# An autoencoder kernel: tile 1's x in three transfers, w in two, and the end of the last tile's y stored by 124 and by 4 rows

**Profiler page.** How to read it: one execution, slowest core, us unless ns; L and a number is a source line. 1 busy time by engine, 2 the same in 40 slices (tenths; PEclk the granted TensorE clock), 3 DMA queues, 4 the chain that set the end, 5 groups by cost and what they waited for, 6 DMA issues and landing times.

```text
span 209.1 us, 5478 instructions
## 1 busy us (share of the span) xinstructions
PE 177.8 (85%) x2272; PEld 129.5 (62%) x2272; DVE 101.8 (49%) x166; ACT 87.2 (42%) x100; POOL 2.1 (1%) x12
## 2 busy tenths in 40 slices
PE   6858569999999999999999999999999999666000
PEld 5757467777677767777767777677767777311000
DVE  0556537566645674467645765466655666000000
ACT  2323200154435543454435543455334633599300
POOL 4000000000000000000000000000000000000000
PEclk9999979999999999999999999999999999999755
DMA  6999999999999999999999999999999999299996
GB/s 232 393 425 452 426 444 420 417 440 390 435 404 310 425 427 431 429 421 434 429 450 407 428 425 425 452 417 431 424 437 421 429 439 408 96 451 396 448 405 298
DMA packets 5732, 85.06 MB, mean 407 GB/s; under 512 B 600, under 2 KB 600, under 8 KB 1368
## 3 DMA queue, kind: packets, MB, share of 16 engines
q1 hardware_dynamic: 3408, 43.10, 49.6%
q10 hardware_dynamic: 2312, 41.79, 46.9%
HBM read 43.10 MB, written 41.79 MB: 406 GB/s over the span
## 4 chain that ended last, share of the span: by engine, by line
PE 72%; DMA 11%; ACT 6%; SPq 2%; issue 1%; ACTq 0%
PE work_ps L337 37%; PE logit_ps L363 17%; PE work_ps L344 17%; DMA x_sb<-in_r_x_dram 11%; ACT y_sb L209 6%; SPq L137 1%; PE work_ps L352 1%; SPq L148 0%; SPq L146 0%; ACT h_sb L222 0%; ACTq L189 0%; ACTq L248 0%; ACTq L221 0%
## 5 line engine op out<-in xcount | busy, mean ns | idle before, releaser
L267 DVE COPY turned<-work_ps 128x512 f32<-128x512 f32 x150 | 94.1, 683 | 74.2 <-PE work_ps L337 74.2
L209 ACT ACTIVATE y_sb<-logit_ps 128x1024 f32<-128x1024 f32 x74 | 72.1, 1029 | 75.9 <-PE logit_ps L363 75.9
L337 PEld LDWEIGHTS work_ps<-ident,x_sb 128*128 128x128 f32 x640 | 79.4, 196 | 33.8 <-issue 25.6
L337 PE MATMUL work_ps<-ident,x_sb 128*128 128x128 f32 x640 | 91.0, 292 | 7.3 <-DMA x_sb<-in_r_x_dram 7.3
L363 PE MATMUL logit_ps<-w_cols,h_sb 32*128 32x512 f32 x296 | 42.2, 639 | 3.1 <-ACT y_sb L209 3.1
L344 PE MATMUL work_ps<-turned,w_sb 128*32 128x128 f32 x1280 | 43.2, 276 | 1.4 <-DMA w_sb<-in_L_rec_w_dram 0.9
L344 PEld LDWEIGHTS work_ps<-turned,w_sb 128*32 128x32 f32 x1280 | 32.5, 109 | 11.0 <-ACT h_sb L222 5.3
L363 PEld LDWEIGHTS logit_ps<-w_cols,h_sb 32*128 32x128 f32 x296 | 11.6, 182 | 11.9 <-issue 6.8
L197 ACT COPY turned<-work_ps 128x512 f32<-128x512 f32 x10 | 5.9, 587 | 13.4 <-PE work_ps L337 13.4
L222 ACT ACTIVATE h_sb<-work_ps,bias 128x128 f32<-128x128 f32 x8 | 2.9, 367 | 16.3 <-PE work_ps L352 16.3
L209 ACT ACTIVATE y_sb<-work_ps 128x1024 f32<-128x1024 f32 x6 | 6.0, 1089 | 0.0
(11 more groups left out here) (11 smaller groups left out, 1.9 us busy)
## 6 DMA issues: line engine op xcount, KB each, us to landing
out_dram<-y_sb ACTq DMA_DIRECT2D x8, 3072.0 KB, 17.6
x_sb<-in_r_x_dram SPq DMA_DIRECT2D x7, 3072.0 KB, 22.1
out_dram<-y_sb ACTq DMA_DIRECT2D x8, 2029.0 KB, 18.8
x_sb<-in_r_x_dram SPq DMA_DIRECT2D x7, 2029.0 KB, 22.4
x_sb<-in_r_x_dram SPq DMA_DIRECT2D x4, 1024.0 KB, 9.2
w_sb<-in_L_rec_w_dram SPq DMA_DIRECT2D x1, 1024.0 KB, 9.5
x_sb<-in_r_x_dram SPq DMA_DIRECT2D x1, 1005.0 KB, 16.6
w_sb<-in_L_rec_w_dram SPq DMA_DIRECT2D x1, 256.0 KB, 11.3
```

Source lines behind the costliest of these rows:

```text
L209: nc.scalar.activation(cols[:, e * per:(e + 1) * per, :], logits[:, e * per * BANK:(e + 1) * per * BANK].rearrange("p (g v) -> p g v", v=B ...
L267: nc.vector.tensor_copy(turned[:, slot, :], bank[:, :]).then_inc(round_copied, 1)
L337: ins = nc.tensor.transpose(bank[:, j * P:(j + 1) * P], blocks[:, m, :], ident[:, :])
```

**Starting point.**

| | us |
|---|---|
| three runs | 210.47, 212.0, 211.1; median 211.1 |
| the profiled execution | 210.87, span 209.1 |
| TensorE busy (matmuls) | 177.8 (85%) |
| VectorE busy | 101.8 (49%) |
| ScalarE busy | 87.2 (42%) |
| moved by DMA | 43.10 MB read, 41.79 MB written, 406 GB/s over the span |
| mean granted clock of TensorE | 0.959 |

**Computes.**

```python
# r_x: (1024, 10202) float32, mostly zeros; w: (10202, 32); b: (32,)
h = jax.nn.sigmoid(x @ w + b)
y_pred = jax.nn.sigmoid(h @ w.T)     # (1024, 10202) float32
```

**Change tried.** Tile 1's x comes in three transfers instead of two: chunk 0, chunks 1 and 2, chunks 3 and 4. TensorE waits for each before the first chunk that it holds. The first four chunks of w come in two transfers of two chunks, the second behind x's third chunk of tile 0. The last store of the last tile leaves out the last 960 columns (9242 to 10201); SyncE's queue stores them in two transfers, rows 0 to 123 and rows 124 to 127, once the last sigmoid is done. Tile 1 no longer counts on the semaphores of the later loads, so the counts that the loop waits for fall by one on odd tiles.

```diff
--- before.py
+++ after.py
@@ -4,6 +4,7 @@
 
 
 def rec_autoencoder(nc: bass.Bass, x: bass.AP, w: bass.AP, b: bass.AP, y: bass.AP):
+
 
 
 
@@ -37,6 +38,10 @@
     EARLY = ROUNDS // 2
     WARM = 16
     MOVES = [0, 3]
+    SECOND = [slice(0, 1), slice(1, 3), slice(3, 5)]
+    W_FIRST = 2
+    STRIP = 960
+    STRIP_ROWS = [slice(0, 124), slice(124, P)]
     LATE = 2
     assert D == 32 and BLOCKS % (ROUND * CHUNK_ROUNDS) == 0 and TILES % 2 == 0 and TILES >= 4
     assert CHUNKS == 5
@@ -88,6 +93,7 @@
         logit_ps = pb("logit_ps", [P, G * BANK])
 
         w_loaded = sem("w_loaded")
+        w_more_loaded = sem("w_more_loaded")
         w_end_loaded = sem("w_end_loaded")
         w_end_trimmed = sem("w_end_trimmed")
         w_cols_ready = sem("w_cols_ready")
@@ -99,6 +105,7 @@
         pool_step = sem("pool_step")
 
         x_first = [sem(f"x_first{i}") for i in range(CHUNKS)]
+        x_second = [sem(f"x_second{i}") for i in range(len(SECOND))]
         x_loaded = [sem(f"x_loaded{i}") for i in range(2 * len(MOVES))]
         round_turned = sem("round_turned")
         round_copied = sem("round_copied")
@@ -109,8 +116,10 @@
         h_ready = sem("h_ready")
         logits_ready = sem("logits_ready")
         probs_ready = sem("probs_ready")
+        strip_stored = sem("strip_stored")
         stored = [sem(f"stored{i}") for i in range(2 * len(MOVES))]
 
+        w_part = w_sb[:, 0:CHUNKS - 1, :, :].rearrange("p c m d -> p c (m d)")
         w_rows = w[0:(CHUNKS - 1) * CHUNK, :].rearrange("(c p m) d -> p c (m d)", c=CHUNKS - 1, p=P)
         w_end_rows = w[chunk_cols(CHUNKS - 1), :].rearrange("(p m) d -> p (m d)", p=P)
 
@@ -143,19 +152,27 @@
 
             load_first(0)
             load_first(1)
-            sp.dma_start(w_sb[:, 0:CHUNKS - 1, :, :].rearrange("p c m d -> p c (m d)"), w_rows).then_inc(w_loaded, 16)
+            sp.dma_start(w_part[:, 0:W_FIRST, :], w_rows[:, 0:W_FIRST, :]).then_inc(w_loaded, 16)
             load_first(2)
+            sp.dma_start(w_part[:, W_FIRST:, :], w_rows[:, W_FIRST:, :]).then_inc(w_more_loaded, 16)
             sp.dma_start(w_sb[:, CHUNKS - 1, :, :].rearrange("p m d -> p (m d)"), w_end_rows
                          ).then_inc(w_end_loaded, 16)
             load_first(3)
             load_first(4)
-            for k in range(len(MOVES)):
-                load(1, 1, k)
+            for k, chunks in enumerate(SECOND):
+                cols = slice(chunks.start * CHUNK, min(V, chunks.stop * CHUNK))
+                sp.dma_start(x_sb[:, 1, cols], x_tiles[1, :, cols]).then_inc(x_second[k], 16)
             with sp.Fori(0, (TILES - 2) // 2) as i:
                 for e in range(2):
                     tile_step(2 * i + e, e)
+
+            end = slice(V - STRIP, V)
+            sp.wait_ge(probs_ready, EVACS * CHUNKS * TILES)
+            for rows in STRIP_ROWS:
+                sp.dma_start(y_tiles[TILES - 1, rows, end], y_sb[rows, (TILES - 1) % 2, end]).then_inc(strip_stored, 16)
             for each in stored:
                 sp.wait_ge(each, 16 * TILES // 2)
+            sp.wait_ge(strip_stored, 16 * len(STRIP_ROWS))
 
         @block.gpsimd
         def _(pool):
@@ -185,8 +202,11 @@
 
                 for k in range(len(MOVES)):
                     if c + 1 == move_stop(k):
+                        cols = move_cols(k)
+                        if isinstance(t, int) and (t, c) == (TILES - 1, CHUNKS - 1):
+                            cols = slice(cols.start, V - STRIP)
                         act.wait_ge(probs_ready, EVACS * (CHUNKS * t + c + 1))
-                        act.dma_start(y_tiles[t, :, move_cols(k)], y_sb[:, parity, move_cols(k)]
+                        act.dma_start(y_tiles[t, :, cols], y_sb[:, parity, cols]
                                       ).then_inc(stored[parity * len(MOVES) + k], 16)
 
             def copy_round(r):
@@ -293,6 +313,7 @@
                     dve.wait_ge(bias_loaded, 16)
                     nc.vector.transpose(bias[:, :], bias_rows[:, :]).then_inc(bias_ready, 1)
                 if r == 4 * CHUNK_ROUNDS - 2:
+                    dve.wait_ge(w_more_loaded, 16)
                     w_columns(2, 4)
             dve.wait_ge(w_end_loaded, 16)
             w_columns(4, 5)
@@ -320,6 +341,10 @@
 
                 if early(t):
                     pe.wait_ge(x_first[c], 16)
+                elif isinstance(t, int) and t == 1:
+                    for k, chunks in enumerate(SECOND):
+                        if c == chunks.start:
+                            pe.wait_ge(x_second[k], 16)
                 elif c in MOVES:
                     pe.wait_ge(x_loaded[parity * len(MOVES) + MOVES.index(c)], 16 * use)
                 blocks = x_sb[:, parity, chunk_cols(c)].rearrange("r (p m) -> r m p", p=P)
@@ -388,12 +413,14 @@
                 turn(0, 0, None, c, False)
                 if c == 1:
                     pe.wait_ge(w_loaded, 16)
+                if c == W_FIRST + 1:
+                    pe.wait_ge(w_more_loaded, 16)
                 if c >= 1:
                     add(0, 0, c - 1)
             pe.wait_ge(w_end_trimmed, 2)
             pe.wait_ge(consts_ready, 1)
             for c in range(CHUNKS):
-                chunk_step(1, 1, 1, c, False)
+                chunk_step(1, 1, None, c, False)
                 if c >= LATE:
                     pe.wait_ge(w_cols_ready, c - LATE + 1)
                     decode(0, 0, c - LATE, c == LATE)
@@ -402,7 +429,7 @@
                 for e in range(2):
                     t = 2 * i + 2 + e
                     for c in range(CHUNKS):
-                        chunk_step(t, e, i + 1 + e, c, True)
+                        chunk_step(t, e, i + 1, c, True)
                         if c >= LATE:
                             decode(t - 1, 1 - e, c - LATE, False)
             last = (TILES - 1) % 2
```

**Estimate beforehand.** Bounds: TensorE waiting for x in the opening, DMA engines saturated from 65 to 160 us. A 4 to 4.5 us lead closes 4.2 us of DMA idle, giving 207; with the doubtful strip, 207.8 us, range 205.8 to 210.8.

**After the run.** Run time went up by 0.94%.

| | median us | runs | ratio to before, 95% interval |
|---|---|---|---|
| before | 211.1 | 210.47 to 212.0 | |
| changed | 213.35 | 211.88 to 213.92 | 1.0094 (1.0051 to 1.0136) |

The kernel became slower by 2.25 us, about 1%. The ratio is estimated from the single runs and so differs a little from the quotient of the medians. The profiled execution took 213.35 us, its span is 211.6 us (before: 210.87 and 209.1).

The account below looks back on a forecast made before the run.

Parts of the forecast that it names:

- The step on the strip: Last store's 0.49 MB on four of sixteen engines: 4.6 us against 1.15 evenly, up to 3.5 us back; 6 in 10.
- The discount for uneven engines: At the end: the strip's cost of up to 3.5 us would be partly hidden by uneven DMA engines.
- strongest way to a slower time: The strip's four engines are late and end the kernel late, and full buffers stall mid-way: about 213.5 us.
- The rule for the number of engines: On the strip: 124 rows use the largest divisor up to 16, which is 4 engines; no row showed it.
- The step on the opening: Tile 1's first chunk lands 4.9 us earlier; TensorE starts at about 24.7 instead of 28.14, gaining 4 to 4.5 us.
- mostly avoids the slow group: Tile 1's first 16 transposes, 3.63 us where later groups take 2.2, would mostly be avoided; 1.4 us of the gain.
- The step from TensorE's lead to the end: End stores issue as much earlier, closing the DMA engines' 4.2 us idle between 175 and 185 us; about 4 us.
- The step on w: In tile 0: splitting w removes small waits that the end of tile 0 hides.

**Why the prediction was wrong.**

**What decided it.** The forecast was 207.8 us, the measured time 213.35. The cause is the strip: the last 960 columns of y, stored by 124 and by 4 rows, lay on four of the sixteen DMA engines, and those went on alone for about 5 us. The semaphore events in the trace count them: a store that all engines carry raises its semaphore 16 times as its bytes land, read here as one landing for each engine, and the strip's two transfers together raise theirs only eight times. With the strip put back into one store the kernel took 209.35 us, 4.0 us less; with the strip kept but cut into 112 and 16 rows 209.72 us, 3.6 us less; the strip alone in the kernel before took 216.87 us against 210.93. The rest of the change made the kernel faster by 1.6 us, 0.9933 of before (0.9905 to 0.9961).

The shape of the end tells it in the trace. The first two lines are stretches of the kernel before, the last is one of the changed kernel (the last two numbers are the DMA share and GB/s):

```profile
203.00:205.00 2.00, 0.00 (x0) 0.00 (x0) 0.00 (x0) 0.00 (x0) 0.00 (x0) 0.50 0.91 390
205.00:208.00 3.00, 0.00 (x0) 0.00 (x0) 0.00 (x0) 0.00 (x0) 0.00 (x0) 0.50 0.82 352
```

```profile
205.00:210.00 5.00, 0.00 (x0) 0.00 (x0) 0.00 (x0) 0.00 (x0) 0.00 (x0) 0.50 0.22 74
```

In the kernel before, the share stays near 1 and then drops, as the last store is dealt evenly. In the changed kernel it leaves a shelf, whose height gives the engines that are busy: 0.22 x 16 = 3.5, so four with short pauses.

**The step on the strip: seen, and mis-sized. This is the step that failed.** The prediction named this mechanism and gave it 6 in 10, with up to 3.5 us back, but then put the likeliest time only 0.8 us over its sum without it. Weighted by its own chance the strip should have had 2 us, and taken as likelier than not its whole price. The price itself was also too low. It took 26.6 GB/s an engine from the saturated stretch; while the four engines worked alone they moved 74 GB/s together, 18.5 each, on rows of 3840 bytes. At that rate the strip's 0.49 MB take 6.6 us and not 4.6. The other engines have 1.15 us less to do, so against an even end the price is 5.5 us and not 3.5, an estimate.

The discount for uneven engines was right in kind. Without the strip one engine lands its share of the last store 3.5 us after the first, and the strip's time runs beside that; in the kernel before, all sixteen land within 0.7 us. So the strip cost 4.0 us in the one and 5.9 us in the other. For the profiled runs of the first pair the terms add up: 5.5 us, and 1.3 us for a later store of tile 6 (179.34 against 178.00 us), less the 3.5 - 0.7 = 2.8 us that were lost already without the strip, make 4.0; the spans are 211.6 and 207.5 us.

The prediction's "strongest way to a slower time" had 213.5 us, which is where the kernel came out, but that number was met by luck: it asked for a stall by full buffers in the middle as well, and there was none, as TensorE was busy for all of 65 to 160 us in the changed kernel:

```profile
65.00:160.00 95.00, 95.00 (x1244) 68.84 (x1243) 56.37 (x95) 44.53 (x49) 0.00 (x0) 1.00 1.01 429
```

The rule for the number of engines held. The Trainium skill, "DMA: Bandwidth & Descriptors", section "Why a DMA increments its semaphore by 16 and not by 1", states that a transfer uses the largest number of engines up to 16 that divides its slowest dimension, here the rows: 4 for 124 rows and 4 for 4. The trace agrees: eight landings for the two transfers, and a shelf of 0.22. The rule gives 16 for 112 and for 16 rows, and 15 for 120 rows with 8 for 8 rows. The traces agree there too, with 32 and with 23 = 15 + 8 landings, and both kernels took 209.72 us, within 0.4 us of the kernel with no strip.

**The step on the opening: right in kind.** The forecast was that tile 1's first chunk would land early enough for TensorE to start near 24.7 us instead of 28.14. With tile 1's x in three transfers alone it started at 24.44 us, held by VectorE's memset and no longer by x. In the changed kernel it was 26.55, because TensorE waited in another place: 2.72 us for the fourth chunk of tile 0, at the end of which the granted clock was 0.50 of full speed, the 1.2 GHz level, and 16 transposes took 3.63 us. So "mostly avoids the slow group" failed for that run: the slow group was moved from tile 1 to tile 0.

**The step from TensorE's lead to the end: mis-sized.** The forecast let the whole lead, about 4 us, arrive at the end by closing the DMA engines' idle time of 4.2 us between 175 and 185 us. The lead did arrive there: without the strip the store of tile 6's first three chunks was issued at 178.00 us instead of 182.34, 4.3 us earlier. The time fell by 1.6. The idle time didn't close either. Without the strip, 5 x 0.24 + 5 x 0.06 = 1.5 us of it are left, as the traffic ahead of it also ended earlier (the first engine landed the store before at 176.3 us instead of 178.1):

```profile
175.00:180.00 5.00, 2.96 (x30) 0.95 (x18) 0.29 (x1) 3.35 (x6) 0.00 (x0) 1.00 0.76 318
180.00:185.00 5.00, 3.42 (x24) 0.96 (x24) 0.00 (x0) 5.00 (x7) 0.00 (x0) 1.00 0.94 400
```

Most engines gained the whole lead: the first one landed the last store at 203.58 us instead of 207.93. But the last one landed it at 207.04 us instead of 208.63, only 1.6 us earlier, and it ends the kernel. The share shows it too: without the strip it is 1.01 from 200 to 203 us, and then 0.09 for three microseconds (0.09 x 16 = 1.4 engines). The mean share had hidden that the idle time wasn't the same for all engines. It shows in the kernel before:

```profile
178.00:179.00 1.00, 1.00 (x27) 0.48 (x23) 0.00 (x0) 0.34 (x1) 0.00 (x0) 1.00 0.47 195
179.00:180.00 1.00, 0.60 (x24) 0.33 (x13) 0.29 (x1) 1.00 (x2) 0.00 (x0) 1.00 0.28 98
180.00:181.00 1.00, 0.35 (x4) 0.31 (x8) 0.00 (x0) 0.60 (x1) 0.00 (x0) 1.00 0.08 32
```

Half of the engines were out of work at 178 us, but some worked on to 180 and beyond. The idle time let the late ones catch up: the store that landed around it, from 178.1 us on, spans 5.8 us from its first to its last engine, and each of the four stores behind it at most 0.7. Without the strip the store ahead spans 6.1 us and the four behind it 3.3 to 3.5: where the idle time is shorter, an engine that is late stays late to the end. No run made the engines even, so this is read from the traces and not shown by an experiment, and why an engine falls behind stays open. The lead also wasn't the limit any more. In the run with 112 and 16 rows the store of tile 6's first three chunks was issued at 179.47 us, 1.5 us later than without the strip, and in the run with 120 and 8 rows at 177.36, 0.6 us earlier; the spans are 207.6 and 207.9 us, against 207.5.

**The step on w: right in the time, not in the waits.** That the split of w brings no visible time was forecast: the two kernels without the strip, with and without it, took 209.35 and 210.05 us, with overlapping intervals. But the forecast had it remove small waits. It shortens the wait for tile 0's third chunk from 1.41 to 0.64 us and adds one for the fourth, behind the second half of w. All five profiled kernels with w split have that wait, 1.28 to 2.75 us long, and none of the three with w whole. This is the line of the kernel with a strip of 480 columns:

```profile
16.53 2.22 PE L362 MATMUL work_ps<-ident,x_sb 128*128 128x128 f32 x16 [1.29 <-DMA x_sb<-in_r_x_dram]
```

With waits of 1.29 and 1.28 us tile 1 starts at 24.49 and 24.31 us, about as early as with w whole (24.44); with 2.68 to 2.75 us it starts at 25.18 to 26.66 us.

**What to carry to other kernels.**

A transfer that ends a kernel is priced by its most loaded DMA engine and not by its bytes over the whole rate: look first at over how many engines its rows are dealt, and cut rows into counts that use all or nearly all of them (112 and 16, or 120 and 8, cost at most 0.4 us here; 124 and 4 cost 4.0). Idle time of the DMA engines in the mean share is an upper bound of what an earlier start can give back, as it is spread unevenly (here 4.2 us of it, and 1.6 us came back); read how it begins and how the last stretch falls off, in steps of 1 us. Where a mechanism is judged likelier than not and priced, its price belongs in the sum.

**What the runs showed that was not expected.**

- On the strip, with rows of 3840 bytes, an engine moved about 21 GB/s while busy (74 GB/s over 3.5 engines) and 18.5 with its pauses; on the long rows of the other stores about 26.8 (352 GB/s over 0.82 x 16 engines).
- In the long saturated stretch the DMA engines fall apart: one store, dealt evenly, landed over 5.8 us in the kernel before and over 6.1 us without the strip. An idle stretch brought them back to within 0.7 us in the first.
- The price of the four-engine strip isn't linear in its bytes: 480 columns cost 1.0 us, 960 cost 4.0, and 480 columns are, by an estimate, 0.25 MB / 74 GB/s = 3.3 us of work for the four engines, most of which fits beside the engine that ends 3.5 us late without any strip.
- TensorE's clock doesn't always fall in the same pause. After 2.72 us without x the changed kernel got 0.50 of the clock from 18 to 20 us, and 16 transposes took 3.63 us; after 2.75 us at the same place the kernel without the strip kept 1.00, and they took 2.22 us. The stretch in the changed kernel and, behind it, in the kernel without the strip:

```profile
18.00:20.00 2.00, 2.00 (x10) 2.00 (x11) 0.69 (x1) 0.06 (x1) 0.00 (x0) 0.50 1.05 438
```

```profile
18.00:20.00 2.00, 2.00 (x16) 1.93 (x16) 1.03 (x2) 0.59 (x1) 0.00 (x0) 1.00 1.01 421
```
